# Attention with top-k masking: the loop over head groups turned so that neighbouring groups overlap, and scores made in 512-column pieces in four PSUM buffers

## The edit

Two things are done together. (1) `CHUNK` is 512 in place of 1024: a piece of scores has at most 512 columns, there are four buffers for pieces in place of two, and TensorE waits for the pair before the last to be read, so that it can make one pair while VectorE reads the other. A group has 160 pieces in place of 96. Two pairs, in place of one, are made a step ahead, and where a tile has more than 8 pieces VectorE reads 4, in place of 2, between two searches. (2) The loop over groups is turned: steps 0 to 2 of the first group stand ahead of it, its body runs steps 3 to 18 of a group, where tiles 16 and up are those of the next group (so steps 16 to 18 are also steps 0 to 2 of the next group), and the last group's steps stand behind it. Keys, guesses, values and weights of the next group are loaded in the body, each behind a wait for its last reader. The loops get a hint for the jump back. ScalarE's store of an output tile moves from step k's first third for tile k-4 to its second third for tile k-3.

```diff
-CHUNK = 1024
+CHUNK = 512
...
+def hinted(nc, engine, times):
+
+    return nc.Fori(0, times, engines=(engine,), hint_back_edge=True)
...
-        self.tile = batches()
+        self.tile = 2 * batches()
...
-        self.n = len(self.tile)
+        self.n = len(batches())
...
-        part_max = sb("part_max", [P, R, 2])
+        part_max = sb("part_max", [P, R, S // CHUNK])
...
-        ps_s = pb("at_ps_s", [P, 2, CHUNK])
+        ps_s = pb("at_ps_s", [P, 4, CHUNK])
...
+        LAST = G - 1
+
+        def steps(first, last):
+
+            def known(v):
+                return v >= 0 and (v < NB or not last)
+
+            def searched(v):
+                return known(v) and plan.search[v]
+            return (range(0, 3) if first else range(3, NB + 3)), known, searched
...
-            with sp.Fori(0, G) as g:
-                def load_q(s):
-                    sp.wait_ge(scores_ready, PRIMED + CH * g + (plan.chunk0[s - 3] if s >= 4 else 0))
-                    sp.dma_start(qt[:, s % 4], qk_d[g, 1, :, bass.ts(plan.tile[s], P)]).then_inc(q_in[s % 4], 16)
-
-                sp.wait_ge(scores_ready, PRIMED + CH * g)
-                sp.dma_start(kt[:], qk_d[g, 0]).then_inc(qk_in, 16)
-                for s in range(4):
-                    load_q(s)
-                sp.wait_ge(thr_ready[2], PRIMED + SE * g)
-                sp.dma_start(guess[:], stat_d[g].rearrange("p a (t r) -> p a t r", r=R)).then_inc(guess_in, 16)
-                sp.wait_ge(pv_done, PRIMED + BL * g)
-                sp.dma_start(v_sb[:], vt_d[:, :, g].rearrange("t p d -> p t d")).then_inc(v_in, 16)
-                sp.wait_ge(f_summed, PRIMED + T * g)
-                sp.dma_start(f_weights[:], wf[:, :, bass.ds(g * P, P)]).then_inc(f_weights_in, 16)
...
+            def load_k(g, d):
+                sp.wait_ge(scores_ready, PRIMED + CH * g + CH * d)
+                sp.sem_inc(load_turns)
+                sp.dma_start(kt[:], qk_d[g + d, 0]).then_inc(qk_in, 16)
...
+            def load_v(g, d):
+                sp.wait_ge(pv_done, PRIMED + BL * g + BL * d)
+                sp.sem_inc(load_turns)
+                sp.dma_start(v_sb[:], vt_d[:, :, g + d].rearrange("t p d -> p t d")).then_inc(v_in, 16)
+
+            def load_forward(g, d):
+                sp.wait_ge(f_summed, PRIMED + T * g + T * d)
+                sp.sem_inc(load_turns)
+                sp.dma_start(f_weights[:], wf[:, :, bass.ds((g + d) * P, P)]).then_inc(f_weights_in, 16)
+                sp.dma_start(f_bias[:], bb[:, bass.ds((g + d) * P, P)]).then_inc(f_weights_in, 16)
+
+            def load_q(g, s):
+                sp.wait_ge(scores_ready, PRIMED + CH * g + (plan.chunk0[s - 3] if s >= 4 else 0))
+                sp.sem_inc(load_turns)
+                sp.dma_start(qt[:, s % 4], qk_d[g + s // NB, 1, :, bass.ts(plan.tile[s], P)]).then_inc(q_in[s % 4], 16)
...
+            def rest(g):
+                for s in range(6, NB):
+                    load_q(g, s)
+                    load_tile(g, s - 3)
+
+            with hinted(nc, mybir.EngineType.SP, LAST) as g:
+                rest(g)
+                load_q(g, NB)
+                load_tile(g, T - 3)
+                load_q(g, NB + 1)
+                load_tile(g, T - 2)
+                load_q(g, NB + 2)
+                load_k(g, 1)
+                load_q(g, NB + 3)
+                load_tile(g, T - 1)
+                load_tile(g, T)
+                load_guess(g, 1)
+                load_q(g, NB + 4)
+                load_forward(g, 1)
+                load_tile(g, T + 1)
+                load_q(g, NB + 5)
+                load_tile(g, T + 2)
+                load_v(g, 1)
+            rest(LAST)
+            for t in range(T - 3, T):
+                load_tile(LAST, t)
...
-            with pe.Fori(0, G) as g:
+
+            def program(g, first, last):
+                ks, known, searched = steps(first, last)
+
                 def scores(s, pair):
 
                     _, k0, n, ch = pair[0]
                     if ch == plan.chunk0[s]:
+                        if s % NB == 0:
+                            pe.wait_ge(qk_in, PRIMED + 16 * g + 16 * (s // NB) + 16)
                         pe.wait_ge(q_in[s % 4], PRIMED + 16 * (NB // 4) * g + 16 * (s // 4) + 16)
-                    pe.wait_ge(scores_read, PRIMED + CH * g + ch)
+                    pe.wait_ge(scores_read, PRIMED + CH * g + (ch - 2 if ch >= 2 else 0))
...
-                            mm = pe.matmul(ps_s[:, ch % 2, k:k + w], qt[rows, s % 4], kt[rows, k0 + k:k0 + k + w],
+                            mm = pe.matmul(ps_s[:, ch % 4, k:k + w], qt[rows, s % 4], kt[rows, k0 + k:k0 + k + w],
...
-                pe.wait_ge(qk_in, PRIMED + 16 * g + 16)
-                for pair in pairs(0):
-                    scores(0, pair)
-                for k in range(NB + 3):
-
-                    ahead = [(k + 1, p) for p in pairs(k + 1)[1 if k else 0:]] if k + 1 < NB else []
-                    if 0 <= k - 2 < NB:
+                if first:
+                    for pair in pairs(0):
+                        scores(0, pair)
+                for k in ks:
+
+                    ahead = [(k + 1, p) for p in pairs(k + 1)[2 if k and (k + 1) % NB else 0:]] if known(k + 1) else []
+                    if known(k - 2):
                         turn_inverse(k - 2)
                         blocks(k - 2, block_runs(k - 2)[0], ahead[:1])
                         spread_inverse(k - 2)
                         ahead = ahead[1:]
-                    if 0 <= k - 1 < T:
+                    if known(k - 1):
                         forward(k - 1, 0, ahead[:1])
                         forward(k - 1, 1, ahead[1:])
                     else:
                         for piece in ahead:
                             scores(*piece)
-                    if 0 <= k - 2 < NB:
+                    if known(k - 2):
                         blocks(k - 2, block_runs(k - 2)[1])
-                    if 0 <= k - 1 < NB and plan.search[k - 1]:
-                        if k >= 2:
-                            pe.wait_ge(share_ready, PRIMED + NB * g + k - 1)
+                    if searched(k - 1):
+                        pe.wait_ge(share_ready, PRIMED + NB * g + k - 1)
                         raise_flag(k - 1)
-                    for pair in pairs(k + 2)[:1] if k + 2 < NB else []:
+                    for pair in pairs(k + 2)[:2] if known(k + 2) and (k + 2) % NB else []:
                         scores(k + 2, pair)
-                    if 0 <= k - 2 < NB:
+                    if known(k - 2):
                         blocks(k - 2, block_runs(k - 2)[2])
+
+            program(0, True, False)
+            with hinted(nc, mybir.EngineType.PE, LAST) as g:
+                program(g, False, False)
+            program(LAST, False, True)
...
-                        if 0 <= k - 2:
+                        if known(k - 2):
                             at = R if here else 0
                             probes[0][at:at] = [lambda: copy_share(k - 2)]
-                    if 0 <= k - 1 < T:
                         probes[1][2:2] = [lambda: copy_forward(k - 1)]
-                    if 0 <= k - 2 < NB:
+                    if known(k - 2):
                         copy_inverse(k - 2)
...
-                        if n == 0 and k - 2 == NB - 1:
+                        if n == 0 and known(k - 2) and not known(k - 1):
                             copy_share(k - 2)
-                        if n == 0 and k - 4 >= 0:
-                            store(k - 4)
-                        if n == 0 and 0 <= k - 2 < T:
+                        if n == 0 and known(k - 2):
                             store_forward(k - 2)
-                store(NB - 1)
+                        if n == 1 and known(k - 3):
+                            store(k - 3)
+
+            program(0, True, False)
+            with hinted(nc, mybir.EngineType.Activation, LAST) as g:
+                program(g, False, False)
+            program(LAST, False, True)
...
-                    V.tensor_scalar(gap_of(s, r, plan.keys[s])[:, k0:k0 + n], ps_s[:, ch % 2, 0:n], SCALE, None, ALU.mult, ALU.max,
+                    V.tensor_scalar(gap_of(s, r, plan.keys[s])[:, k0:k0 + n], ps_s[:, ch % 4, 0:n], SCALE, None, ALU.mult, ALU.max,
                                     accum_out=part_max[:, r, k0 // CHUNK:k0 // CHUNK + 1]).then_inc(scores_read, 1)
...
                 def candidates(s, r, between):
 
                     N = plan.keys[s]
-                    between(2)
+                    between(2 if plan.chunks[s + 2] <= 2 * R else 4)
...
-                dve.wait_ge(guess_in, PRIMED + 16 * g + 16)
-                for piece in pieces(0):
-                    read_scores(0, piece)
-                take_max(0)
-                for k in range(NB + 3):
-                    mine = 0 <= k - 1 < NB and plan.search[k - 1]
-                    here = 0 <= k < NB and plan.search[k]
-                    ahead = pieces(k + 1) if k + 1 < NB else []
+                if first:
```

(84 more changed lines are left out.)

61 lines of the change are left out of this document (28 added, 33 removed).

## What the kernel has to compute

```python
draft = jnp.einsum('bhqd,bhkd->bhqk', qr, kr)
draft = draft + jnp.where(causal_future, neg, 0.0)
num_remain = max(min(Sq, MIN_REMAIN), Sq - int(Sq * MASK_OUT))      # 204
_, draft_indices = jax.lax.top_k(draft, num_remain)
mask = neg everywhere, 0.0 at draft_indices, neg at causal_future
scores = jnp.einsum('bhqd,bhkd->bhqk', qr, kr) / sqrt(HD) + mask
attn = jax.nn.softmax(scores, axis=-1)
out = jnp.einsum('bhqk,bhkd->bhqd', attn, v)
...
x = x + out @ Wo.T + ffn(xn)
```

## Baseline

| | before |
|---|---|
| median of 3 runs | 5421.88 us (5415.79 to 5432.88) |
| the profiled execution: its time, its span | 5423.82 us, 5422.0 us |
| mean granted TensorE clock | 0.697 |
| TensorE matmuls busy | 3991.8 us (74%) |
| VectorE busy | 3637.7 us (67%) |
| ScalarE busy | 3162.2 us (58%) |
| GpSimd busy | 1685.5 us (31%) |
| reads of scores by VectorE, L1144 | 768, 910 ns mean |

### Profiler output for the unedited kernel

How to read it: one execution, slowest core, us unless ns; L and a number is a source line. 1 busy time by engine, 2 the same in 40 slices (tenths; PEclk the granted TensorE clock), 3 DMA queues, 4 the chain that set the end, 5 groups by cost and what they waited for, 6 DMA issues and landing times. The chain is left out here.

```text
span 5422.0 us, 87793 instructions
## 1 busy us (share of the span) xinstructions
PE 3991.8 (74%) x22724; PEld 2262.4 (42%) x22724; DVE 3637.7 (67%) x15533; ACT 3162.2 (58%) x5196; POOL 1685.5 (31%) x1119
## 2 busy tenths in 40 slices
PE   6578888777627776776677677767876777677779
PEld 5434444344414443344344434433443444344434
DVE  2222322788778886888688778868886888688821
ACT  1011111688527875886588568857884788478700
POOL 0000000354214433443354244424542444244300
PEclk8788888567656765667567666765675667566789
DMA  2220001100100001001100100010001000100044
GB/s 95 89 88 40 39 40 44 36 22 18 45 15 18 22 32 38 19 19 34 37 20 20 46 26 17 22 45 22 22 22 45 23 18 28 44 19 22 23 146 136
DMA packets 135206, 210.97 MB, mean 39 GB/s; under 512 B 30265, under 2 KB 97349, under 8 KB 130117
## 3 DMA queue, kind: packets, MB, share of 16 engines
q1 hardware_dynamic: 85510, 154.09, 8.5%
q10 hardware_dynamic: 49120, 50.71, 2.7%
HBM read 151.53 MB, written 53.22 MB: 38 GB/s over the span
## 5 line engine op out<-in xcount | busy, mean ns | idle before, releaser
L883 POOL TENSOR_TENSOR near<-side,gap 128x512 f32<-128x512 fp8e4 (+14 forms) x480 | 1070.4, 2248 | 1844.1 <-DVE gap L1280 1144.5
L1053 ACT ACTIVATE junk<-gap,thr 128x512 fp8e4<-128x512 f32 (+14 forms) x960 | 1204.3, 1255 | 265.0 <-DVE thr L1165 223.9
L913 PE MATMUL at_ps_s<-at_kt,at_qt 32*128 32x512 f32 (+3 forms) x2560 | 987.7, 906 | 284.5 <-DVE gap L1144 241.0
L1193 DVE MAX8 cand<-near 128x8 f32<-128x128 f32 (+20 forms) x5280 | 932.6, 252 | 75.7 <-POOL near L883 65.8
L945 PE MATMUL at_ps_o<-pt,v_sb 128*32 128x128 f32 x8704 | 544.9, 329 | 553.5 <-ACT pt L1037 549.5
L1144 DVE TENSOR_SCALAR_CACHE_REDUCE gap<-at_ps_s 128x1024 f32<-128x1024 f32 (+7 forms) x768 | 670.0, 910 | 350.2 <-PE at_ps_s L920 184.9
L933 PE MATMUL at_ps_t<-at_id_sb,gap 128*128 128x128 f32 x4352 | 832.2, 334 | 0.0
L1037 ACT ACTIVATE pt<-at_ps_t 128x512 f32<-128x512 f32 x1088 | 633.3, 593 | 318.2 <-PE at_ps_t L933 317.3
L1053 ACT ACTIVATE side<-gap,thr 128x512 fp8e4<-128x512 f32 (+14 forms) x480 | 601.6, 1253 | 271.4 <-DVE thr L1183 250.1
L1280 DVE SCALAR_TENSOR_TENSOR gap<-gap,cut,exps 128x512 f32<-128x512 f32 (+14 forms) x480 | 653.4, 1415 | 133.6 <-issue 88.3
L933 PEld LDWEIGHTS at_ps_t<-at_id_sb,gap 128*128 128x128 f32 x4352 | 592.0, 170 | 239.6 <-issue 230.8
(11 more groups left out here) (172 smaller groups left out, 3710.5 us busy)
## 6 DMA issues: line engine op xcount, KB each, us to landing
f_xt<-xt_d SPq DMA_DIRECT2D x128, 512.0 KB
qk_d<-qk SPq DMA_DIRECT2D x16, 1024.0 KB, 3.9
xin<-x SPq DMA_DIRECT2D x16, 512.0 KB, 3.9
xt_d<-xt ACTq DMA_DIRECT2D x16, 512.0 KB, 2.7
h_xt<-xt_d ACTq DMA_DIRECT2D x4, 2048.0 KB, 14.1
w_sb<-wqk SPq DMA_DIRECT2D x8, 1024.0 KB, 6.7
at_kt<-qk_d SPq DMA_DIRECT2D x8, 1024.0 KB, 6.9
at_qt<-qk_d SPq DMA_DIRECT2D x128, 64.0 KB, 2.6
```

Of the source, the lines that this page charges most:

```text
L883: nc.gpsimd.tensor_tensor(near[:, r % 2, 0:n], side[:, r, 0:n], gap_of(s, r, n), ALU.mult).then_inc(near_ready, 1)
L913: mm = pe.matmul(ps_s[:, ch % 2, k:k + w], qt[rows, s % 4], kt[rows, k0 + k:k0 + k + w], start=True, stop=not diagonal, skip_group_check=True)
L1053: nc.scalar.activation(signs, gap_of(s, r, N), ACT.Sign, bias=thr[:, s % 3, r:r + 1], scale=-ODD, accum_out=sums[:, s % 2, n, r:r + 1], sa ...
L1193: last = V.max(cand[:, r, p], near[:, r % 2, p * N // PARTS:(p + 1) * N // PARTS])
```

## A guess before measuring

The prediction took VectorE to set the pace in the attention stage. From 5421.9 us it took 154 us for the turned loop's borders and 60 us net for the four buffers, giving 5208 us, range 5130 to 5300 us.

## Measured

The edit cost 1.8% of the run time.

The changed kernel takes 5521.26 us (5508.74 to 5524.5, 4 runs) against 5420.35 us before: ratio 1.0178, 95% interval 1.0154 to 1.0202. It is 101 us slower, where 5208 us was forecast.

A forecast was written before the change was run, and what follows sets the result against it.

The forecast's parts named there:

- VectorE sets the pace in the attention part, so what shortens its idle time shortens the group: Attention stage: VectorE is busy 410.96 of a group's 523.00 us, so less idle time shortens the group until others' chains show.
- The turned loop saves 22 us at each of 7 borders, 154 us: Borders between groups: 24.5 us of drain, loop edge, loads and first tiles moves under steps 15 and 16, costing about 3 us.
- The splits cost 0.08 us each, 41 us: VectorE's reads of scores: 64 more a group, as two 512-column reads replace one of 1024; 0.08 us each, 41 us.
- Two pairs lie ready, so about 100 us of the waits for scores go, and the pieces gain 60 us net: Inside groups: four buffers remove about 100 of 165 us of VectorE's waits for scores; less 41 us for reads, 60 us.
- Slower would come from up to four pairs back to back ahead of the projection's second half, where TensorE waits for VectorE, 5540 us: TensorE's order: waiting for VectorE there delays transposes, copies and flag, 3 us in 14 large steps of eight groups, 336 us.

## Review

### Why the prediction was wrong

The kernel went from 5420.35 to 5521.26 us (ratio 1.0178, 1.0154 to 1.0202); 5208 us had been forecast, with 0.05 for slower.

**The main cause of the slowdown** is where the smaller pieces fell in two engines' program orders, not their size, their number or the buffers. The schedule deals pairs of pieces of scores out by count: one pair among the first transposes, one ahead of the first part of the feed-forward projection, the rest ahead of its second part. With 512 columns in a piece in place of up to 1024, about half as many columns stood at the first two places, and the rest stood behind a wait for the shares (the inverses of the softmax sums, which ScalarE copies out of PSUM). TensorE's wait there grew from 97 to 267 us, VectorE's longest wait for scores from 3.2 to 6.6 us. VectorE, too, counts pieces: where a tile has 12 of them it read all ahead of the better guess of the threshold (its write of `thr`), 6 of 8 before. TensorE's order alone made that guess late in the step in which tile 9 is searched and a tile of 16 pieces is read, from 16.0 to 20.0 us into the step; in the step of tile 7, where a tile of 12 pieces is read, both orders made it late, from 14.3 to 18.5 us. ScalarE's second set of probes starts with the guess, and its idle time for it grew from 224 to 445 us. With the columns put back at TensorE's old places, and nothing else, the changed kernel took 5326.16 us. With the last pair of the 12-piece tiles read behind the guess, and nothing else, 5433.46 us. With both, the same pieces in the same four buffers in the same loop took 5202.62 us (ratio to the kernel before 0.9597, 0.9576 to 0.9618). And the kernel before, with nothing but the one pair that stood ahead of the first part of the projection moved behind it, took 5732.28 us (1.0565).

Step by step:

- *VectorE sets the pace in the attention part, so what shortens its idle time shortens the group.* Held as a way to sum, but it hid the step that failed. VectorE was busy for 410.96 of 523 us in a group, and its idle time was a link in a loop of four stages: shares on ScalarE, pairs on TensorE, reads and guess on VectorE, probes on ScalarE.
- *The turned loop saves 22 us at each of 7 borders, 154 us.* Right in sign, too large. The border step fell from 39.8 to 15.9 us, 23.9 us, close to the forecast (24.5 us before costs). What it cost elsewhere was put at about 3 us and is 6.5 us: the steps of tiles 2 and 1, which now read the next group's first tiles, went from 33.4 to 39.9 us. And the turned loop alone took 5359.18 us, 61 us less than before: its eight large steps (those in which a tile of 1152 or more keys is read) are 6.0 us a group longer, for a reason the runs leave open.
- *The splits cost 0.08 us each, 41 us.* Nearly right: busy time of the reads went from 670.0 to 718.4 us for 512 more reads, 0.095 us each. The Trainium skill, "Perfetto Trace Analysis", section "Optimizing Scalar/DVE Operations", gives about 125 ns as VectorE's data-access overhead of an instruction on PSUM; the trace's 95 ns lies under it.
- *Two pairs lie ready, so about 100 us of the waits for scores go, and the pieces gain 60 us net.* This is the step that failed. The pieces cost 161 us: the old loop with them took 5581.28 us, and the turned loop went from 5359.18 to 5521.26 us with them. From 1000 to 5200 us the waits rose from 259.0 to 327.1 us in all, and in the eight large steps VectorE's idle time ahead of its reads rose from 157 to 323 us. A buffer helps only if the engine that fills it is at an instruction that fills it: TensorE's next one was a matmul of the projection, waiting for the shares, while buffers stood free. The Trainium skill, "PSUM — Partial Sum Buffer", section "Engine vs sequencer instructions", says that TensorE's matmuls start and complete in program order; the trace agrees, with no pair of scores started in the 2.94 us of that wait in the step of tile 9. The Trainium skill, "Perfetto Trace Analysis", section "Matmuls", says that independent groups should rotate through PSUM banks so that reading one overlaps making the next; this case adds a condition, since the same rotation took 5521.26 us in one order and 5202.62 us in the other.
- *Slower would come from up to four pairs back to back ahead of the projection's second half, where TensorE waits for VectorE, 5540 us.* The place and nearly the time were right, the wait the wrong way round. TensorE's matmuls of scores stood idle for 62.2 us in all, against 284.5 us before; it was VectorE that waited for them. That the time came near is luck. The page of before held a first sign: TensorE's 96.6 us of waits for the shares. But only 14.7 us of them lay in the eight large steps, because the 1024-column pair ahead of the projection's first part filled the time until the shares came: after they held 187 us, and 244 us in the kernel before with that pair moved away. So the row alone did not tell it, and the question was what the wait would be with half the columns ahead of it. The chance of 0.05 for slower was too low.

That the mended kernel's 5202.62 us lies beside the forecast 5208 us does not make the sum right. The turn gave 61 us and not 154. The pieces, once in order, gave 5359.18 - 5202.62 = 157 us on top of the turn, and not 60: the idle time of the reads fell by 269 - 92 = 177 us from the turned loop alone. Two errors of opposite sign met.

Left open: why the eight large steps of the turned loop alone are 6.0 us a group longer. Of these, 2.5 us is VectorE's idle time ahead of its second better guess, where it waits for ScalarE's probes, 1.2 us that ahead of the masking and 0.9 us that ahead of the reads of scores, and no run took apart what brings them. What the hint for the jump back does by itself was not tried either.

### What to carry to other kernels

When the size of a piece changes, every place in the program that hands pieces out by count has changed its meaning: hand them out by columns, or re-deal them on each engine, making first and reading first. Before counting on another buffer, look up what stands ahead of the producer's next fill in its own program order, and how long it would wait there with the work that the change leaves ahead of it; work moved behind such a wait arrives later by the whole wait. And price a delay at the consumer that starts a chain with it (here the guess that ScalarE's probes wait for), not by the idle time of the busiest engine.

### What the runs showed that was not expected

The place of a single instruction group was worth more than the buffers: moving one pair per step in the kernel before cost 312 us of 5420, and the smaller pieces in four buffers, once in order, gave 157 us. The two reorderings in the changed kernel are worth 195 and 88 us alone and 319 us together, more than their sum; both lie ahead of the same guess, which may be the reason, but no run isolates it.

A write of 4 numbers per partition took up to almost nine times its usual time. Where VectorE read all pieces of a 12-piece tile ahead of the guess, GpSimd's pass over that tile was under way when VectorE wrote the guess. The write then took 1.1 to 1.4 us, not 0.16, in four steps of each group of the changed kernel (35 us over the 8 groups). All 33 long writes there began 0.13 to 0.18 us behind the start of one of GpSimd's instructions and ended within 0.01 us of its end. In the 30 short writes that met the same pass, GpSimd's instruction either started 0.01 to 0.05 us behind the write or had only 0.15 us left. So in these traces VectorE's write ended with GpSimd's instruction wherever that was already under way. What the two engines share there, no run isolates. With the last pair read behind the guess, the write took 0.16 us in those steps again, so the 88 us of that reordering hold this delay as well as the reads.

The TensorE clock moved the result little, if at all: in a steady group 0.66 was granted before, 0.65 after, and 0.66 in the mended kernel.
